# First row tiles and first weight blocks loaded in order of need

**Trace summary.** The page is one execution under the profiler, slowest core; times in us unless marked ns, Lnnn a source line. Parts: engine busy times, 40 slices in busy tenths (PEclk is TensorE's granted clock), DMA queues, the critical chain, the costliest instruction groups (busy, mean ns, idle before and its releaser), DMA issues.

```text
span 1262.7 us, 17650 instructions; the slowest of 8 cores (1259.6 to 1262.7 us)
## 1 busy us (share of the span) xinstructions
PE 1187.1 (94%) x6309; PEld 577.1 (46%) x6432; DVE 451.9 (36%) x769; ACT 497.7 (39%) x807; POOL 16.7 (1%) x35
## 2 busy tenths in 40 slices
PE   1899999999999999999978999999999999999985
PEld 0444444444444444444434555555555554444442
DVE  3641122111110000412045565555545544354444
ACT  2531111111110000047878776665656553332221
POOL 1000000000000000000000000000000000000000
PEclk9999999999999999999999999999999999999999
DMA  9529552211004041412033221221111003232333
GB/s 191 181 32 152 84 84 47 37 34 34 1 1 84 25 92 40 144 56 96 33 97 106 82 84 68 68 59 43 51 51 51 17 1 67 92 113 97 125 126 116
DMA packets 25572, 93.57 MB, mean 74 GB/s; under 512 B 2960, under 2 KB 3088, under 8 KB 24592
## 3 DMA queue, kind: packets, MB, share of 16 engines
q1 hardware_dynamic: 21024, 67.28, 16.2%
q0 software_dynamic: 4464, 25.17, 12.0%
HBM read 105.02 MB, written 12.58 MB: 93 GB/s over the span
## 4 chain that ended last, share of the span: by engine, by line
PE 90%; DVE 3%; DMA 2%; issue 2%; ACT 2%; SPq 0%; DVEq 0%; ACTq 0%
PE ps L568 25%; PE ps L657 18%; PE ps L632 17%; PE ps L584 13%; PE ps L677 5%; PE ps L618 4%; DMA xst<-xq 2%; PE ps L613 2%; PE ps L644 2%; PE ps L598 2%; DVE bn L270 0%; PE ps L667 0%; DVE smax L327 0%; DVE bn L271 0%; DVE outt L375 0%
## 5 line engine op out<-in xcount | busy, mean ns | idle before, releaser
L568 PE MATMUL ps<-xnq,wgu_b 128*128 128x512 bf16 x1504 | 332.9, 381 | 3.3 <-ACT xnq L402 1.3
L632 PE MATMUL ps<-kT,qT 128*128 128x512 bf16 x1066 | 252.6, 379 | 3.0 <-ACT kT L474 1.9
L657 PE MATMUL ps<-vn,pT 128*128 128x512 bf16 x1046 | 242.8, 381 | 6.3 <-DVE outt L375 3.4
L568 PEld LDWEIGHTS ps<-xnq,wgu_b 128*128 128x128 bf16 x1536 | 151.0, 98 | 184.2 <-issue 5.8
L584 PE MATMUL ps<-wd_b,hact 128*128 128x512 bf16 x753 | 165.1, 379 | 1.9 <-DVE hact L309 1.1
L632 PEld LDWEIGHTS ps<-kT,qT 128*128 128x128 bf16 x1088 | 104.9, 98 | 121.3 <-issue 3.1
L429 ACT ACTIVATE silu_t<-ps 128x512 bf16<-128x512 f32 x96 | 57.4, 598 | 260.4 <-PE ps L568 260.3
L309 DVE TENSOR_TENSOR hact<-silu_t,ps 128x512 bf16<-128x512 bf16 x96 | 66.1, 689 | 256.5 <-PE ps L568 256.5
L657 PEld LDWEIGHTS ps<-vn,pT 128*128 128x128 bf16 x1088 | 103.7, 98 | 116.7 <-issue 6.0
L518 ACT ACTIVATE pT<-ps 128x1024 bf16<-128x1024 bf16 (+1 forms) x72 | 70.2, 976 | 174.0 <-PE ps L644 174.0
L327 DVE TENSOR_REDUCE smax<-ps 128x1 f32<-128x1024 f32 (+1 forms) x72 | 83.9, 1165 | 100.0 <-PE ps L632 98.4
(11 more groups left out here) (60 smaller groups left out, 699.3 us busy)
## 6 DMA issues: line engine op xcount, KB each, us to landing
wgu_b<-wgu POOLq DMA_DIRECT2D x24, 512.0 KB, 6.8
stgR<-xk SPq DMA_DIRECT2D x24, 512.0 KB, 4.0
stgX<-xk SPq DMA_DIRECT2D x24, 512.0 KB, 3.5
xst<-xq SPq DMA_DIRECT2D x16, 512.0 KB, 15.3
stgA<-xk SPq DMA_DIRECT2D x16, 512.0 KB, 4.7
xres<-xq SPq DMA_DIRECT2D x16, 512.0 KB, 4.4
out<-outt SPq DMA_DIRECT2D x16, 512.0 KB, 2.9
wd_b<-wd POOLq DMA_DIRECT2D x4, 1536.0 KB, 16.4
```

The source lines that it names most:

```text
L568: ins = t.matmul(bank(b + w), wgu[:, hb % 6, w, cc, :], xnq[:, cc, c * 512:(c + 1) * 512], start=(cc == 0), stop=(cc == DC - 1))
L632: ins = t.matmul(bank(2 * (n % 2) + h), qT[:, c, k * 128:(k + 1) * 128], kT[i % 2][:, c, h * 512:(h + 1) * 512], start=(c == 0), stop=(c = ...
L657: ins = t.matmul(bank(4 + e), pT[:, n % 2, x, :], vn[i % 3][:, x, e * 512:(e + 1) * 512], start=(x == 0), stop=(x == 4 * nk - 1))
```

**Old kernel.**

| | us |
|---|---|
| median of 3 runs | 1265.22 |
| lowest and highest | 1264.77 and 1265.58 |
| the profiled execution: its own time | 1264.2 |
| its span on the slowest core | 1262.7 |
| PE busy (matmul) | 1187.1 (94%) |
| ACT busy | 497.7 (39%) |
| DVE busy | 451.9 (36%) |
| software DMA queue (weights) | 25.17 MB, 12.0% of 16 engines' span |
| hardware DMA queue (the rest) | 67.28 MB, 16.2% of 16 engines' span |

**Reference program.**

```python
xn = layernorm(x)
q, k, v = xn @ Wq, xn @ Wk, xn @ Wv
s = softmax(causal(q @ k.T) / sqrt(1024)) @ v
h = silu(xn @ (w_gate / 127).T) * (xn @ (w_up / 127).T)   # w: int32, hidden 3072
g = silu(h @ (w_down / 127).T)
out = x + s * g
```

**Patch.** The small constants are issued after the first four row tiles. Row tile 4 and those after it are held until weight block 0 has landed. Weight block 0 is held until row tile 1 has landed, blocks 1 and 2 until tile 3 has, and blocks 3 and up until tile 7 has.

```diff
         @blk.sync
         def _(s):
-            s.dma_start(out=ident[:], in_=ident_h[:]).then_inc(d_const, 16)
-            s.dma_start(out=maskb[:], in_=mask_h[:]).then_inc(d_const, 16)
             for j in range(NT):
+                if j == 4:
+                    s.dma_start(out=ident[:], in_=ident_h[:]).then_inc(d_const, 16)
+                    s.dma_start(out=maskb[:], in_=mask_h[:]).then_inc(d_const, 16)
+                    s.wait_ge(d_wgu[0], 16)
                 if j >= 8:
                     s.wait_ge(v_nq, j - 7)
                 s.dma_start(out=xst[:, j % 8, :],
...
-            for hb in range(8):
+            g.wait_ge(d_xq[1], 16)
+            load_wgu(0)
+            g.wait_ge(d_xq[3], 16)
+            load_wgu(1)
+            load_wgu(2)
+            g.wait_ge(d_xq[7], 16)
+            for hb in range(3, 8):
                 load_wgu(hb)
             g.wait_ge(t_xq, NT)
```

**Predicted.** TensorE was taken to bound the kernel, but row tiles its start; the third pair at about 35 instead of 44.36 us carries 9.5 us to the end: 1265.2 - 9.5 = 1255.7 us, range 1252.0 to 1260.5.

**Outcome.** The kernel needs nearly the same time, 0.48% less.

| | before | changed |
|---|---|---|
| median of the runs, us | 1264.99 | 1259.07 |
| ratio to before, with its 95% interval | 1 | 0.9952 (0.9937 to 0.9967) |
| the profiled execution: its own time, us | 1264.2 | 1259.04 |
| its span on the slowest core, us | 1262.7 | 1257.4 |
| spans of the eight cores, us | 1259.6 to 1262.7 | 1253.9 to 1257.4 |

The changed kernel is 5.9 us faster; 9.5 us were forecast, 1255.7 us with a range of 1252.0 to 1260.5. Two of the six executions of the changed kernel, in which one die ran at a lower granted clock (1435.5 and 1439.3 us), are left out of the ratio; the other four alone have a median of 1258.98 us.

The account below looks back on a forecast made before the run.

Parts of the forecast that it names:

- That the start is bound by the row tiles, and through tile 7: Kernel start: waits run through tile 7, landing at about 37.5 us before the change; the third pair starts at 44.36.
- First matmul at 18 to 19 us: Kernel start: tile 3 lands at 11 to 12 us; first weight matmul comes at 18 to 19, 13 us earlier.
- 3 MB at the mixed 229 GB/s take 13 us, so tile 7 lands at about 28: Tiles 4 to 7 start after block 0 lands at about 15 us, sharing engines with blocks 1 and 2.
- the way to a slower kernel: Holds add landing delays, block 0 lands late: tile 7 at 42 us, kernel 1270 us; chance of slower 0.04.
- One number for tile 7 on every core: Tile 7's landing was put at about 28 us, with no figures by core.
- The 6.8 us from tile 7 to the third pair: Third pair follows tile 7 by the same 6.8 us as before, starting at about 35 us instead of 44.36.
- The idle time of some 4 us: Before the third pair: TensorE waits some 4 us for tile 7, landing at about 28 us.
- Nothing of the rest changes: After the third pair: VectorE's statistics set the pace as before; TensorE carries the 9.5 us gain to the end.

**Why the prediction was right in its direction and 3.6 us too large.**

**The main cause.** The kernel went from 1264.99 to 1259.07 us because the weight blocks 0 to 5, which had taken over half of the DMA engines' time from the start (65.0% against 39.0% for the rows from 24 to 28 us), are held back, so that row tiles 4 to 7 are there 6 to 10 us earlier (statistics of tile 7 at 27.6 to 31.6 us by core, from 37.2 to 38.7). With all weight blocks issued at once and the rest of the change kept, the ratio to the kernel before was 0.9998 (0.9988 to 1.0009): no gain is left. With the weight holds alone, put into the kernel before, it was 0.9922 (0.9908 to 0.9936), against 0.9956 (0.9942 to 0.997) for the whole change on the same chip.

**That the start is bound by the row tiles, and through tile 7: right.** The prediction followed the chain through tile 7 to the third pair of weight matmuls, not the first. The first matmul came 10.5 us earlier (31.69 to 21.15), the third pair 5.2 us (44.36 to 39.14), and the span 5.3 us. A reading by the first matmul would have missed by a factor of two.

**First matmul at 18 to 19 us: 2 to 3 us early on the slowest core, and of no effect.** On the slowest core tile 3 landed at about 13 us, not 11 to 12, and the constants, put behind the four tiles, kept the first transposes waiting until 13.71 us, which also held up ScalarE's work for tiles 2 and 3. The prediction had no term for the constants. With them back in front tile 0 came 2.5 us later, and the first matmul no earlier (19.8 to 22.0 us by core, against 19.1 to 21.2).

**"3 MB at the mixed 229 GB/s take 13 us, so tile 7 lands at about 28": the term that was mis-sized.** Block 0 landed at 16.0 us, one later than forecast, and the statistics of tile 7 started at 31.64 on the slowest core: 15.6 us. The rate of 229 GB/s was that of a mixture in full flow. After the hold there was no mixture at first: the tiles issued at 16.09 had no packet before 20 us, while the weights alone moved 0.55 MB in 4 us, 138 GB/s. That holds for all eight cores, where the first packet of the rows came 3.5 to 4.8 us after the issue. The slowest core lost more ahead of that: blocks 1 and 2 were issued at 13.59, after tile 3 had landed last of all cores there, and the weights' queue moved only 0.05 MB from 14 to 16 us, against 0.26 to 0.36 MB on the seven others; its tile 4 was ready at 27.1, theirs at 23.1 to 25.8. From 20 to 24 us the mixture moved 0.64 MB, 160 GB/s. The rows' 335 to 348 GB/s came only at the end. Three kernels show the two costs. With block 2 taken out from ahead of the tiles, tile 7 came at 24.9 to 29.6 us instead of 27.6 to 31.6. Without the hold of tile 4 it came at 26.9 to 29.2, and the ratio was 0.9932 (0.9916 to 0.9948). With the hold and the constants' move both undone the kernel gained 4.3 us more by the ratios (0.9922 against 0.9956), and that is clear of the noise. Putting the constants back alone brought no gain (0.996), so the hold of tile 4 for block 0 is what costs most likely; by itself, the ratio without it (0.9932) has an interval that overlaps the changed kernel's. The prediction named such landing delays only as the way to a slower kernel; they came true in part, inside a faster one.

**One number for tile 7 on every core: too simple.** Of the eight cores core 4 did what was forecast (tile 7 at 27.6 us, span 8.8 us shorter); core 1 had tile 7 at 31.6 and its span 4.7 us shorter, and the time is that of the slowest. Why the tiles' landings spread over 4.0 us, when they spread over 1.5 us before, wasn't tried; the lull of the weights' queue from 14 to 16 us on core 1 is one part of it.

**The 6.8 us from tile 7 to the third pair: 7.5 us.** The idle time of some 4 us that the prediction foresaw was there (4.36 us), but it had a price that the sum left out. The granted clock was 0.65 from 32 to 36 us and 0.60 from 36 to 41, a mean between the levels of 1.2 and 2.4 GHz, and the 32 transposes of tiles 4 to 7 took 1.86 us for the first 16 and 1.93 us for the others; before, 8 of them took 0.61 us at a granted clock of 1.00. With the weight holds alone TensorE idled 1.45 us, the granted clock was 1.00 from 32 to 36 us, and the third pair followed tile 7's statistics by 6.77 us (29.05 to 35.82). By the lag the lower clock cost about 0.7 us up to the third pair, and it went on into it: from the statistics of tile 7 to those of tile 8 it was 12.3 us, against 11.2 on the slowest core before the change and with the weight holds alone, so about 1.2 us in all.

**Nothing of the rest changes: right for the time, not for every core.** From 130 to 600 us TensorE's busy time is the same on each core before and after (466.6 us on core 1, 464.2 on core 4, of 470), and on cores 0 to 4 the gain at the statistics of tile 8 (5.0 to 8.8 us) is in the spans within 1.3 us (4.7 to 8.8 us). Cores 5, 6 and 7 lost 1.2, 1.8 and 2.7 us of it afterwards. From 45 to 80 us their granted clock was 0.95, 1.00 and 1.00 before the change and 0.90 after it, where cores 0 to 4 had 0.90 both times; that fits, and no experiment separates it. These cores don't set the time.

The sum with the measured terms: 9.5 less 3.6 us for tile 7 (31.6 instead of 28) less 0.7 us for the clock is 5.2 us, the shift of the third pair between the two traces (44.36 to 39.14); at the statistics of tile 8 it is 4.8 us (48.75 to 43.98), in the spans 5.3, and the medians differ by 5.9.

**What to carry to other kernels.**

Where the first matmuls wait for data of two kinds, follow the chain to the last wait before the pipeline is steady: that wait's transfer sets the gain, and the first matmul doesn't. Hold back the bulky transfers that aren't needed yet, but let the ones that are needed run on in their queue without a hold: here the held tiles had their first packet 3.5 to 4.8 us after their release, and SyncE's part of the change, with this hold, took back 4.3 of 9.9 us. After a hold, reckon with the order in which the queues fill again, and not with the rate of a mixture in full flow, and take the slowest core's landing for the time.

**What the runs showed of the hardware that was not expected.**

- A row transfer issued while the weight queue kept the engines full had its first packet over 4 us after its issue (16.09 to past 20 us), and 3.5 to 4.8 us after it on the eight cores; the first one of the kernel, on idle engines, was issued at 1.06 and had its first packet between 2.2 and 2.4 us. The Trainium skill, "DMA: Bandwidth & Descriptors", section "Latency and other measured facts", gives about 0.6 us for the first byte of such a transfer; the measurement decides, and under load it was several times that.
- The converted weights moved 138 GB/s as written with the engines at 96.6%, and plain rows 335 GB/s at 95.8%. A block of 512 KB is then worth more than two row tiles of the same size as written.
- The two constants, 160 KB, in front of the queue delayed tile 0 by about 2.5 us (its statistics at 7.3 to 8.0 us by core, against 4.7 to 5.5), of which 0.9 us is the later issue of tile 0 (1.98 instead of 1.06).
- TensorE's granted clock fell to a mean of 0.60 to 0.65 in the 9 us that began with 4.36 us of idle time on the changed kernel's slowest core, and stayed at 1.00 with 1.45 us of idle time at the same place in the kernel with the weight holds alone. The length of the idle time doesn't settle it: in that kernel the clock fell on core 6 after 1.86 us, and not on core 4 after 2.06 us.
- At the start of the kernel the column of the granted clock doesn't tell TensorE's pace. It shows 1.00 from 17 to 36 us before the change, but on the slowest core 8 transposes at 19.31 took 1.01 us, and the weight loads of the first pair came 0.43 us apart until 34.6 and twice as fast after that.
